# Where the scores for the maxima stand among the matmuls of an attention unit: between the halves of the turned scores and of the values

**Profile.** How to read it: one execution, slowest core, us unless ns; L and a number is a source line. 1 busy time by engine, 2 the same in 40 slices (tenths; PEclk the granted TensorE clock), 3 DMA queues, 4 the chain that set the end, 5 groups by cost and what they waited for, 6 DMA issues and landing times.

```text
span 2782.1 us, 58757 instructions
## 1 busy us (share of the span) xinstructions
PE 2402.6 (86%) x24102; PEld 1553.7 (56%) x24102; DVE 1690.7 (61%) x3980; ACT 1144.5 (41%) x1655; POOL 918.9 (33%) x1092
## 2 busy tenths in 40 slices
PE   4766898987799689999999999999976874898999
PEld 3734677776455445555555555555544663555776
DVE  3786444443677567777777777777655556652111
ACT  3024232222233236556565565666634341333333
POOL 0235222223577344444444444444311003320000
PEclk8579999999799769999999999999989887998999
DMA  3034212222101000000000000000000001000000
GB/s 125 1 106 159 90 51 83 59 73 59 32 27 32 4 1 4 2 4 2 5 2 5 2 5 2 5 4 2 2 1 1 1 1 61 2 2 1 1 8 8
DMA packets 71527, 71.91 MB, mean 26 GB/s; under 512 B 51040, under 2 KB 64480, under 8 KB 68832
## 3 DMA queue, kind: packets, MB, share of 16 engines
q1 hardware_dynamic: 68944, 66.36, 7.4%
q10 hardware_dynamic: 2320, 1.79, 0.2%
HBM read 43.90 MB, written 24.25 MB: 24 GB/s over the span
## 4 chain that ended last, share of the span: by engine, by line
PE 50%; DVE 11%; issue 2%; ACT 1%; POOL 1%; DMA 1%; POOLq 0%; SPq 0%; DVEq 0%; PEldq 0%; another core or an unknown queue 0%; ACTq 0%
PE turned L472 11%; DVE negM L607 6%; PE pair L415 6%; PE values L450 6%; PE pair L1455 4%; PE turned L1437 4%; PE misc L520 3%; PE misc L532 2%; PE misc L549 2%; PE misc L557 1%; PE misc L505 1%; DVE negM L605 1%; PE turned L1355 1%; PE turned L1167 1%; DVE bn L1767 1%
## 5 line engine op out<-in xcount | busy, mean ns | idle before, releaser
L607 DVE TENSOR_REDUCE negM<-pair 128x2 bf16<-128x512 f32 x1152 | 745.1, 692 | 252.8 <-PE pair L415 213.2
L573 ACT ACTIVATE PX<-turned 128x1024 f32<-128x1024 f32 (+1 forms) x640 | 614.7, 1000 | 563.4 <-PE turned L472 335.9
L472 PE MATMUL turned<-qs,qk 32*128 32x256 f32 (+1 forms) x5120 | 365.9, 400 | 4.6 <-ACT PX L573 4.5
L450 PE MATMUL values<-PX,values_of_heads 128*32 128x256 f32 (+1 forms) x4608 | 334.3, 385 | 0.2 <-ACT PX L573 0.2
L415 PE MATMUL pair<-kf_bf,qk_bf 32*128 32x256 bf16 x2048 | 263.4, 273 | 19.5 <-DVE negM L607 6.2
L472 PEld LDWEIGHTS turned<-qs,qk 32*128 32x128 f32 x5120 | 235.3, 187 | 71.6 <-issue 44.0
L725 POOL TENSOR_SCALAR qs<-mix,keep 128x256 f32<-128x256 f32 x160 | 149.3, 942 | 342.1 <-PE turned L472 314.4
L744 POOL TENSOR_TENSOR qk_bf<-mix,head_mask 128x1024 bf16<-128x1024 f32 x80 | 154.4, 1930 | 210.8 <-ACT mix L582 146.3
L415 PEld LDWEIGHTS pair<-kf_bf,qk_bf 32*128 32x128 bf16 x2048 | 105.3, 93 | 196.6 <-DVE negM L607 137.5
L727 POOL TENSOR_SCALAR qk<-mix,head_mask,setup_sum 128x256 f32<-128x256 f32 x320 | 174.6, 559 | 0.0
L450 PEld LDWEIGHTS values<-PX,values_of_heads 128*32 128x32 f32 x4608 | 105.9, 109 | 105.0 <-issue 69.9
(11 more groups left out here) (452 smaller groups left out, 4123.5 us busy)
## 6 DMA issues: line engine op xcount, KB each, us to landing
values_of_heads<-relay_on SPq DMA_DIRECT2D x16, 576.0 KB, 4.3
relay_mixed<-mix SPq DMA_DIRECT2D x8, 640.0 KB, 3.0
PX<-relay_mixed SPq DMA_DIRECT2D x8, 640.0 KB, 4.3
relay_on<-late SPq DMA_DIRECT2D x4, 1152.0 KB, 5.2
relay_on<-mix SPq DMA_DIRECT2D x4, 1152.0 KB, 5.2
relay_v<-V64s SPq DMA_DIRECT2D x4, 1040.0 KB, 5.4
relay_v<-late SPq DMA_DIRECT2D x4, 1040.0 KB, 5.2
V64s<-relay_v SPq DMA_DIRECT2D x4, 1040.0 KB, 7.4
```

What stands on the lines that cost most here:

```text
L450: mm = pe.matmul(outs[r], V8[:, v % 2, t, 4 * r + ORDER[k], :], source[:, t * S:(t + 1) * S - q0], start=first, stop=last and not A.gp is ...
L472: mm = pe.matmul(outs[t][r], km[u % 2][strip(r), ORDER[k], t * P:(t + 1) * P], qs[u % 2][strip(r), k // 2, first[t]:S], start=t == 0, stop ...
L573: act.activation(PX[:, slot:slot + 2, 0:cols], ST[half][:, :, 0:cols], ACT.Exp, scale=8 ** -0.5).then_inc(done["ex_exped"], 1)
L607: ins = dve.tensor_reduce(M, PAIR[:, i, :].rearrange("p (t s) -> p t s", t=NT), X_AXIS, ALU.max, negate=True)
```

**Timings so far.**

| what | value |
|---|---|
| time, median of 3 | 2771.74 us |
| profiled execution: own time, span | 2783.91 us, 2782.1 us |
| busy share of the span: TensorE, VectorE, ScalarE | 86%, 61%, 41% |
| one unit of the steady state (turned scores of step 0 start at 1405.38 and again at 1421.13) | 15.75 us |
| in that stretch busy: TensorE, VectorE, ScalarE | 15.26, 12.41, 9.53 us |
| granted TensorE clock in that stretch | 1.00 |
| steps 0, 1, 2, 3 of such units (from turned scores to turned scores) | 4.36, 3.64, 3.55, 4.20 us |
| chain that ended last, 1405 to 1422: turned L472, maxima L607, scores L415, values L450 | 30.3%, 15.3%, 14.7%, 13.4% |

**Computes.**

```python
def expert_step(acc, params):
    qw, qb_, kw, kb_, vw, vb_, ow, ob_, g = params
    q = (x @ qw.T + qb_).reshape(B, S, H, Dh).transpose(0, 2, 1, 3)
    k = (x @ kw.T + kb_).reshape(B, S, H, Dh).transpose(0, 2, 1, 3)
    v = (x @ vw.T + vb_).reshape(B, S, H, Dh).transpose(0, 2, 1, 3)
    scores = jnp.einsum('bhqd,bhkd->bhqk', q, k) * scale
    p = jax.nn.softmax(scores, axis=-1)
    o = jnp.einsum('bhqk,bhkd->bhqd', p, v)
    o = o.transpose(0, 2, 1, 3).reshape(B, S, E) @ ow.T + ob_
    return (acc + o * g[..., None], None)
out, _ = jax.lax.scan(expert_step, jnp.zeros_like(x), (qW, qb, kW, kb, vW, vb, oW, ob, gates))
```

**Modification.** The expert layer gets its own copies of the two functions of TensorE and VectorE; the other two users of the old functions keep the old order. In the copy, a step's order on TensorE is: the first half of the turned scores (t = 0), the scores of strip 0, the second half of the turned scores, the scores of strip 1, the values' first half, the scores of strips 2 and 3, the values' second half, then the small matmuls. Within a half of the turned scores the strips go 1, 2, 3, 0. The transposes that stood between the two halves of the values (of the maxima in step 0, of the normalized output in step 3) stand in front of both. On VectorE the two products of the normalization (step 2) move from behind the second maximum to between the first and the second; the rest of its order is the same. The waits are the same in kind: a strip's scores wait for the maximum two strips before.

```diff
+        def expert_pe(pe, A, u):
...
+            def turned_scores(k, t):
+                for r in (1, 2, 3, 0):
+                    mm = pe.matmul(bank[r][:, t * S:(t + 1) * S], km[u % 2][strip(r), ORDER[k], t * P:(t + 1) * P], qs[u % 2][strip(r), k // 2, :],
+                                   start=t == 0, stop=t == NT - 1)
...
+                    turned_scores(k, 0)
+                if nx:
+                    score(k, 0)
+                if own:
+                    turned_scores(k, 1)
+                if nx:
+                    score(k, 1)
+                if own and k == 0:
...
+                        mm = pe.transpose(MISC[:, :].bitcast(BF16)[:, t * P:(t + 1) * P], negM[:, 1, t, :], ident_bf[:, :])
...
+                if ep and k == 3:
...
+                        mm = pe.transpose(MISC[:, t * P:(t + 1) * P], acc[:, t, :], ident)
...
+                if valued:
+                    value_half(earlier[0], 0, earlier[1])
+                if nx:
+                    score(k, 2)
+                    score(k, 3)
+                if valued:
+                    value_half(earlier[0], 1, earlier[1])
...
+        def expert_dve(dve, A, u):
...
+                if nx:
+                    maximum(k, 0)
+                if ep and k == 2:
+                    dve.wait_ge(done["dve_norm_step"], steps + 2)
+                    for t in range(NT):
+                        o = acc[:, t, :].rearrange("p (h i d) -> p i h d", i=2, d=8)
+                        ins = dve.tensor_tensor(o, T[:, t, :, :, 0:8], r[:, t, :, :].unsqueeze(3).broadcast_to([P, 2, 8, 8]), ALU.mult)
+                    ins.then_inc(done["ex_normed"], 1)
+                if nx:
+                    maximum(k, 1)
+                if own and k == 0:
+                    take_shift(1, u)
+                if nx:
+                    maximum(k, 2)
+                    maximum(k, 3)
...
-                unit_pe(pe, experts, u)
+                expert_pe(pe, experts, u)
...
-                unit_dve(dve, experts, u)
+                expert_dve(dve, experts, u)
```

More of the change, by code:

```diff
@@ L397, in strip, with score, value_half @@
             return slice(32 * r, 32 * r + 32)
+        def expert_pe(pe, A, u):
+            ep, own, nx, n2 = A.at(u)
+            def score(k, r):
+                v, n = u + 1, 16 * (u + 1) + 4 * k + r
+                if k == 0 and r == 0:
+                    pe.wait_ge(done["ex_bf_ready"], v + 1)
+                if some(n - 1):
+                    pe.wait_ge(done["ex_max_taken"], n - 1)
+                for t in range(NT):
+                    mm = pe.matmul(PAIR[:, r % 2, t * S:(t + 1) * S], qm_bf[v % 2][strip(r), ORDER[k], t * P:(t + 1) * P],
+                                   kf_bf[v % 2][strip(r), :], start=True, stop=True)
+                mm.then_inc(done["ex_scored"], 1)
+            def turned_scores(k, t):
+                for r in (1, 2, 3, 0):
+                    mm = pe.matmul(bank[r][:, t * S:(t + 1) * S], km[u % 2][strip(r), ORDER[k], t * P:(t + 1) * P], qs[u % 2][strip(r), k // 2, :],
+                                   start=t == 0, stop=t == NT - 1)
+                if t == NT - 1:
+                    mm.then_inc(done["ex_scoredT"], 1)
+            def value_half(k, t, v):
+                if t == 0:
+                    pe.wait_ge(done["ex_exped"], 2 * (4 * v + k) + 2)
+                    if k == 0:
+                        pe.wait_ge(done["ex_v_placed"], v + 1)
+                    if k % 2 == 0 and some(2 * v + k // 2):
+                        pe.wait_ge(done["ex_o_copied"], 2 * v + k // 2)
+                first, last = k % 2 == 0 and t == 0, k % 2 == 1 and t == NT - 1
+                for r in range(4):
+                    mm = pe.matmul(VO[strip(r), k // 2 * S:(k // 2 + 1) * S], V8[:, v % 2, t, 4 * r + ORDER[k], :], PX[:, k % 2 * 4 + r, t * S:(t + 1) * S],
+                                   start=first, stop=last)
+                if t == NT - 1:
+                    mm.then_inc(done["ex_valued"], 1)
+            for k in range(4):
+                if own:
+                    pe.wait_ge(done["ex_shift_ready"], 2 * u + 1 + k // 2)
+                    if some(4 * u + k):
+                        pe.wait_ge(done["ex_exped"], 2 * (4 * u + k))
+                    if k == 0:
+                        pe.wait_ge(done["ln_yT"], 4)
+                        pe.wait_ge(done["ex_masked"], u + 1)
+                    turned_scores(k, 0)
+                if nx:
+                    score(k, 0)
+                if own:
+                    turned_scores(k, 1)
+                if nx:
+                    score(k, 1)
+                if own and k == 0:
+                    pe.wait_ge(done["ex_max_taken"], 16 * u + 16)
+                    pe.wait_ge(done["ex_v_taken"], u + 2 if nx else u + 1)
+                    if u >= 2:
+                        pe.wait_ge(done["ex_added"], u - 1)
+                    for t in range(NT):
+                        mm = pe.transpose(MISC[:, :].bitcast(BF16)[:, t * P:(t + 1) * P], negM[:, 1, t, :], ident_bf[:, :])
+                    mm.then_inc(done["ex_max_turned"], 1)
+                if ep and k == 3:
+                    pe.wait_ge(done["ex_normed"], u)
+                    if nx:
+                        pe.wait_ge(done["ex_shift_ready"], 2 * u + 3)
+                    for t in range(NT):
+                        mm = pe.transpose(MISC[:, t * P:(t + 1) * P], acc[:, t, :], ident)
+                    mm.then_inc(done["ex_on_turned"], 1)
+                valued = own if k > 0 else ep
+                earlier = (k - 1, u) if k > 0 else (3, u - 1)
+                if valued:
[5 more added lines that the diff above has]
+                    value_half(earlier[0], 1, earlier[1])
+                if n2 and k == 0:
+                    if A.gate is not None:
+                        pe.wait_ge(done["expert_loaded"], ((u + 2) // B + 1) * 16)
+                    pe.wait_ge(done["ln_yT"], A.batch(u + 2) // 2 + 1)
+                    if own:
+                        pe.wait_ge(done["ex_shift_ready"], 2 * u + 2)
+                    if some(u + 2):
+                        pe.wait_ge(done["ex_v_taken"], u + 2)
+                    for a, (weight, data) in enumerate(A.qk(u + 2)[0:2]):
+                        mm = pe.matmul(MISC[:, a * S:(a + 1) * S], weight, data, start=True, stop=True)
+                    mm.then_inc(done["ex_qk_projected"], 1)
+                if ep and k == 1:
+                    pe.wait_ge(done["ex_o_copied"], 2 * u)
+                    if own:
+                        pe.wait_ge(done["ex_shift_ready"], 2 * u + 2)
+                    if n2:
+                        pe.wait_ge(done["ex_qk_taken"], u + 3)
+                    if u >= 2:
+                        pe.wait_ge(done["ex_added"], u - 1)
+                    for t in range(NT):
+                        for g in range(2):
+                            mm = pe.transpose(MISC[:, (2 * t + g) * P:(2 * t + g + 1) * P], OT[:, g, t * P:(t + 1) * P], ident)
+                    mm.then_inc(done["ex_o_turned"], 1)
+                if nx and k == 2:
+                    pe.wait_ge(done["ex_max_taken"], 16 * (u + 1) + 8)
+                    if n2:
+                        pe.wait_ge(done["ex_qk_taken"], u + 3)
+                    if ep:
+                        pe.wait_ge(done["ex_normed"], u)
+                    pe.wait_ge(done["ex_v_taken"], u + 2)
+                    if own:
+                        pe.wait_ge(done["ex_shift_ready"], 2 * u + 2)
+                    for t in range(NT):
+                        mm = pe.transpose(MISC[:, :].bitcast(BF16)[:, t * P:(t + 1) * P], negM[:, 0, t, :], ident_bf[:, :])
+                    mm.then_inc(done["ex_max_turned"], 1)
+                if ep and k == 3:
+                    pe.wait_ge(done["ex_onT_ready"], u)
+                    for t in range(NT):
+                        mm = pe.matmul(MISC[:, t * P:(t + 1) * P], onT[:, t * P:(t + 1) * P], A.wo(u - 1), start=True, stop=True)
+                    if not n2:
+                        mm.then_inc(done["ex_projected"], 1)
+                if n2 and k == 3:
+                    if nx:
+                        pe.wait_ge(done["ex_shift_ready"], 2 * u + 3)
+                    pe.wait_ge(done["ex_qk_taken"], u + 3)
+                    for t in range(NT):
+                        mm = pe.matmul(MISC[:, S + t * D:S + (t + 1) * D], A.v(u + 2)[1][:, t * P:(t + 1) * P], A.v(u + 2)[0], start=True, stop=True)
+                    mm.then_inc(done["ex_projected" if ep else "ex_v_projected"], 1)
@@ L408, in score_pair @@
                         pe.wait_ge(done["negS_ready"], v + 1)
[L409 to L418, removed]
                 n = 16 * v + 4 * k + 2 * half
@@ L471, in unit_pe @@
                         for r in range(4):
[L472 to L479, removed]
+                            pe.matmul(outs[t][r], km[u % 2][strip(r), ORDER[k], t * P:(t + 1) * P], qs[u % 2][strip(r), k // 2, first[t]:S],
```

(65 more changed lines are left out.)

**After the run.** The kernel now needs 1.5% more time.

The change makes the kernel slower: 2818.68 us median (2817.59 to 2821.67), beside 2773.17 us for the kernel before. The ratio is 1.0151, with a 95% interval of 1.0112 to 1.0189. I had forecast 2761 us.

A forecast was written before the change was run, and what follows sets the result against it. TensorE was taken to bound the expert layer nearly everywhere; the step terms summed to 0.1 to 0.2 us less a unit, times 64 units about 10 us of 2771.74, giving 2761 us, 8 times in 10 between 2722 and 2796.

The forecast's parts named there:

- step 0: Expert layer, step 0: projections wait for VectorE, whose maxima now start earlier; claimed 0.2 us less.
- step 3: Expert layer, step 3: the transposes no longer part the values; claimed 0.1 us less.
- step 2: Expert layer, step 2: the normalization's products, 0.48 us, stand ahead of the second maximum; claimed about 0.2 us more.
- The mechanism of the gain: Expert layer, each step: first maximum starts some 0.5 us earlier, after half of the turned scores; second ends as much earlier.
- step 1: Expert layer, step 1: earlier maxima and half of the values behind strip 3's scores cancel; stays near 3.65 us.
- The strongest way to the other side: Single-strip scores overlap less in TensorE, strip 3's wait exposed in all four steps; 0.5 us a unit more, 2804 us.
- The exponentials: Expert layer: 1.94 us of exponentials start 0.1 us later; the loop is 3.5 us and mostly hidden.

**Why the prediction was wrong.**

The main cause of the slowdown is that half of the values (the sums weighted by the exponentials; 0.57 us of TensorE) was moved behind the scores of strip 3, which wait for VectorE's second maximum: VectorE takes the row maxima of the four strips in turn out of two banks, and a strip's scores need the maximum two strips before to be taken. Before, both halves ran while VectorE took the two maxima and cost nothing in steps 1 and 2; now one of the halves stands between that wait and everything after it. With both halves put back ahead of the scores of strips 2 and 3, and all else of the change kept, the kernel took 2746.43 us, 0.9866 of the kernel before, where the change is at 1.0151. A steady unit of the expert layer is 1.33 us shorter by that one move (16.33 to 15.00 us).

It is the largest loss, but a gain stands against it, the early start of the first maximum, and there is a second loss, the two products of the normalization between the first and the second maximum. With the products alone put back behind the second maximum, a unit is 15.93 us and the kernel took 2794.11 us, 1.0046 of the kernel before. With both moves on TensorE undone and the products left, a unit is 15.95 us and the kernel took 2799.33 us, 1.0075. So of the 0.58 us that a unit is longer than before, the products have 0.40 when they are taken away first and 0.20 when they stand alone, and the two moves together have the other 0.18 to 0.38. The new places of the transposes and the new order of the strips within the turned scores were in every one of these kernels; no run tried them alone.

Point by point:

- The mechanism of the gain was right. I said that the first maximum would start about 0.5 us earlier, as its scores follow only half of the turned scores. It starts 0.43 us earlier in step 1's chain (0.90 us into the step, not 1.33). With the scores back behind the whole turned scores the kernel took 2921.68 us, and a unit 18.05 us, 1.72 more.
- I said that in step 1 the early start and the half of the values behind the wait cancel, at 3.65 us. They nearly do, but both terms were sized on the wrong side: 0.43 us gained, 0.57 us paid. The step went from 3.64 to 3.80 us.
- In step 2 I put 0.2 us for the normalization's products ahead of the second maximum. With both moves on TensorE undone and the products left between the maxima, that is what they cost: the step was 3.76 us beside 3.55 before. On top of the two moves they cost twice that: they are in the chain with 0.39 us, and with them alone put back the step fell from 3.89 to 3.50 us.
- The step of the reasoning that failed, and turned the sign, was to charge the half of the values in steps 1 and 2 alone. In step 0 I forecast a gain of 0.2 us, because the projections wait for VectorE, whose maxima start earlier. VectorE was earlier: the add that the projections need ended 2.66 us into the step, not 3.07. But strip 3's scores waited for the second maximum here too, and ahead of the projections now came that wait and then the half of the values: the step stayed at 4.34 us (4.36 before). With both halves ahead of the scores of strips 2 and 3 it was 3.95 us; the gain that I had seen was there, larger than forecast, and the moved half took it.
- In step 3 I forecast 0.1 us less, since the transposes no longer part the two halves of the values. The scores of strips 2 and 3 part them instead, so that nothing is won: the halves take 0.57 us each in the chain, as before. In one piece the sixteen matmuls take 1.00 to 1.02 us, so parting costs about 0.13 us a step. The step became 0.1 us longer, 4.30 for 4.20; the scores of strips 2 and 3 take 0.41 us in it, not 0.33.
- Summed up, I had -0.2, 0, +0.2 and -0.1 us for steps 0 to 3, which is -0.1 for a unit; measured are -0.02, +0.16, +0.34 and +0.10, which is +0.58. Steps 0 and 3 make up 0.38 of the 0.68 us between the two, and by themselves turn the sign.
- The strongest way to the other side that I named had two parts, and the runs keep one of them. Strip 3's wait is exposed in more steps than the two I charged, as said. That single-strip scores overlap less in TensorE does not show: turned scores with the scores of strips 0 and 1 among them take 1.27 to 1.28 us in the chain, and 1.28 to 1.29 us before.
- The exponentials did not matter, as I had said: they end a step only where the half of the values is out of the way (in step 1 the turned scores then wait for them, 0.19 us). They start 0.19 us later into the step than before (1.40 for 1.21 us), where I had 0.1.

The cost of parting the values fits what the Trainium skill says, TensorEngine Tiling (Array Packing), section Key Properties: "Changing tiling mode (not just tile) drains the TensorE". The scores are matmuls of 32 rows by 128 columns and the values of 128 by 32, so that values, scores, values is one change of mode more than values, scores. The trace agrees in kind, with its 0.13 us, but no run here measured a change of mode by itself. Parting is also a part of what the moved half costs: it stands on TensorE's own chain in steps 0 and 3, about 0.3 of the 1.33 us a unit. That share is an estimate from the chains; no run parted the values without putting one half behind the wait.

The Trainium skill, Perfetto Trace Analysis, section Optimization Strategy, advises to find what the gaps of the limiting engine wait for, and to make those dependencies start sooner. By that advice the early scores are right, and the runs agree: the kernel with them and with both halves of the values ahead of the scores of strips 2 and 3 is 1.3% faster than before. What ended behind the gap still had to be counted: with the products in place, the early scores win 0.95 us a unit and the half of the values behind the wait then loses 1.33.

The steady units account for 35 of the 42.4 us that the layer is longer (60 units of 0.58 us), and the last three units for 1.0. The other 7 us are in single units: four of them take 17.66 to 19.58 us instead of 16.33 after the change, while before none is above 16.25. They are eight units apart, where the weights of the next expert are loaded. TensorE's weight loads for the projections wait there for that transfer, 9.9 us in all after the change and 4.0 us before. With the products put back alone the same wait is 3.6 us, so this part is not tied to the moved half of the values; what makes the transfer late in some executions stays open.

**What to carry to other kernels.**

When an engine waits for another at a fixed place, list what it does ahead of the wait and what behind, for each step of the loop. Work ahead is free up to the length of the wait, and work moved behind is paid in full in every step where the wait is on the chain, and in part where the wait is nearly hidden. In this kernel the same half of the values cost nothing ahead of the wait in step 1 and 0.57 us behind it, and in step 0, where little of the wait was exposed, putting it behind cost 0.39 us. Starting the other engine earlier and moving filler behind the wait look like one rearrangement, but are two changes with opposite signs: time them apart.

**What the runs showed that I had not expected.**

- Small bf16 matmuls of one strip of rows can be slid between fp32 matmuls of other strips at no cost that the chain shows: 8 turned scores (16 records) and the scores of two strips took 1.27 to 1.28 us mixed and 1.28 to 1.29 us one after the other.
- A group of matmuls in one shape that is parted by one of another shape takes longer: 0.57 us twice for 1.00 to 1.02.
- The early start of the first maximum is worth more where there is more to lose: it saves 1.72 us a unit with half of the values behind the wait, and 0.95 us with both halves ahead.
- Two products of 0.39 us between the maxima cost 0.21 us a unit with both moves on TensorE undone, and 0.40 us on top of them: a wait that used to hide a part of them was gone.
